# Eight buffers per choice and sixteen loads at once in the combine stage of a graph and mixture-of-experts kernel

## The diff under test

Each choice has eight buffers instead of two, and each unit a semaphore of its own for its loads. SyncE issues all sixteen loads one after the other without a wait. The loops are unrolled in all three engines, so that units have constant numbers and addresses. VectorE and ScalarE do the same operations on the same sizes; ScalarE still issues the store of a unit after its multiplications of the next.

```diff
             return outer.enter_context(nc.semaphore(name))
 
 
-        y = [[sb(f"f_y{k}{b}", [P, UNIT, D]) for b in range(2)] for k in range(CHOICES)]
-        y_in = [sem("f_y_in0"), sem("f_y_in1")]
+        y = [[sb(f"f_y{k}_{g}", [P, UNIT, D]) for g in range(UNITS)] for k in range(CHOICES)]
+        y_in = [sem(f"f_y_in{g}") for g in range(UNITS)]
         weighted = sem("f_weighted")
         added = sem("f_added")
         stored = sem("f_stored")
-        yt = rows_out[0:CHOICES * TOKENS, :].rearrange("(k p j v t) d -> k j v p t d", k=CHOICES, v=2, t=UNIT, p=P)
-        ot = out.rearrange("p (j v t) d -> j v p t d", v=2, t=UNIT)
-        Xu = X[:, :, :, :].rearrange("p (j v w) b (t d) -> p j v (w b t) d", v=2, w=2, t=TILES)
-        Wu = weights[:, :, :, :].rearrange("p (j v w) b (k t) -> p j v (w b) k t", v=2, w=2, t=TILES)
+        yt = rows_out[0:CHOICES * TOKENS, :].rearrange("(k p g t) d -> k g p t d", k=CHOICES, g=UNITS, t=UNIT)
+        ot = out.rearrange("p (g t) d -> g p t d", t=UNIT)
+        Xu = X[:, :, :, :].rearrange("p (g w) b (t d) -> p g (w b t) d", g=UNITS, t=TILES)
+        Wu = weights[:, :, :, :].rearrange("p (g w) b (k t) -> p g (w b) k t", g=UNITS, t=TILES)
 
         def weight(g, k, t):
 
-            return Wu[:, bass.ds(pair(g), 1), par(g), t // TILES, k, t % TILES:t % TILES + 1].rearrange("p a d -> p (a d)")
+            return Wu[:, g, t // TILES, k, t % TILES:t % TILES + 1]
 
         with nc.Block() as block:
             @block.sync
             def _(sp):
-                def body(at):
-                    if g := at(0):
-                        sp.wait_ge(added, count(g, UNIT + 1, back=2))
-                        for k in range(CHOICES):
-                            sp.dma_start(y[k][par(g)][:, :, :], yt[k, bass.ds(pair(g), 1), par(g)].rearrange("a p t d -> (a p) t d")).then_inc(y_in[par(g)], 16)
-
-                sweep(sp, 0, body, UNITS)
+                for g in range(UNITS):
+                    for k in range(CHOICES):
+                        sp.dma_start(y[k][g][:, :, :], yt[k, g]).then_inc(y_in[g], 16)
 
             @block.vector
             def _(dve):
-                def body(at):
-                    if g := at(0):
-                        dve.wait_ge(y_in[par(g)], 32 * pair(g) + 32)
-                        for t in range(UNIT):
-                            x = Xu[:, bass.ds(pair(g), 1), par(g), t, :].rearrange("p a d -> p (a d)")
-                            dve.scalar_tensor_tensor(out=x, in0=y[0][par(g)][:, t, :], scalar=weight(g, 0, t), in1=x,
-                                                              op0=ALU.mult, op1=ALU.add).then_inc(added, 1)
-                        dve.wait_ge(weighted, count(g, 1))
-                        dve.wait_ge(added, count(g, UNIT + 1, UNIT))
-                        x = Xu[:, bass.ds(pair(g), 1), par(g)].rearrange("p a t d -> p (a t d)")
-                        dve.tensor_tensor(x, x, y[1][par(g)][:, :, :].rearrange("p t d -> p (t d)"), ALU.add).then_inc(added, 1)
-
-                sweep(dve, 0, body, UNITS)
+                for g in range(UNITS):
+                    dve.wait_ge(y_in[g], 32)
+                    for t in range(UNIT):
+                        x = Xu[:, g, t, :]
+                        dve.scalar_tensor_tensor(out=x, in0=y[0][g][:, t, :], scalar=weight(g, 0, t), in1=x, op0=ALU.mult, op1=ALU.add).then_inc(added, 1)
+                    dve.wait_ge(weighted, g + 1)
+                    dve.wait_ge(added, (UNIT + 1) * g + UNIT)
+                    x = Xu[:, g].rearrange("p t d -> p (t d)")
+                    dve.tensor_tensor(x, x, y[1][g][:, :, :].rearrange("p t d -> p (t d)"), ALU.add).then_inc(added, 1)
 
             @block.scalar
             def _(act):
-                def body(at):
-                    if g := at(0):
-                        act.wait_ge(y_in[par(g)], 32 * pair(g) + 32)
-                        for t in range(UNIT):
-                            mul = act.activation(y[1][par(g)][:, t, :], y[1][par(g)][:, t, :], ACT.Copy, scale=weight(g, 1, t))
-                        mul.then_inc(weighted, 1)
-                    if g := at(1):
-                        act.wait_ge(added, count(g, UNIT + 1))
-                        act.dma_start(ot[bass.ds(pair(g), 1), par(g)].rearrange("a p t d -> (a p) t d"),
-                                      Xu[:, bass.ds(pair(g), 1), par(g)].rearrange("p a t d -> p (a t) d")).then_inc(stored, 16)
-
-                sweep(act, 1, body, UNITS)
-                act.wait_ge(stored, 16 * (UNITS))
+                def store(g):
+                    act.wait_ge(added, (UNIT + 1) * (g + 1))
+                    act.dma_start(ot[g], Xu[:, g]).then_inc(stored, 16)
+
+                for g in range(UNITS):
+                    act.wait_ge(y_in[g], 32)
+                    for t in range(UNIT):
+                        mul = act.activation(y[1][g][:, t, :], y[1][g][:, t, :], ACT.Copy, scale=weight(g, 1, t))
+                    mul.then_inc(weighted, 1)
+                    if g:
+                        store(g - 1)
+                store(UNITS - 1)
+                act.wait_ge(stored, 16 * UNITS)
 
 
 def program(nc, d, out):
```

## What the kernel has to compute

```python
def _L1_ffn_ref(x, ...):
    shared = gelu(x @ W1s + b1s) @ W2s + b2s
    rw = jax.nn.softmax(x @ Wr, axis=-1)
    topw, topi = jax.lax.top_k(rw, 2)
    topw = topw / jnp.sum(topw, axis=-1, keepdims=True)
    mask = jnp.sum(jax.nn.one_hot(topi, E) * topw[..., None], axis=-2)
    h = gelu(jnp.einsum('bsd,edf->bsef', x, W1p) + b1p)
    priv = jnp.einsum('bsef,efd->bsed', h, W2p) + b2p
    routed = jnp.einsum('bsed,bse->bsd', priv, mask)
    return shared + routed
...
x = x + _L1_ffn_ref(_layernorm(x, axis=-1), ...)
```

## Baseline

| what | value |
|---|---|
| time, median of three runs (lowest, highest) | 1509.43 us (1506.95, 1510.62) |
| the profiled execution's own time | 1510.48 us |
| its span | 1508.6 us |
| mean granted TensorE clock | 0.964 |
| issues of f_y<-rows_out (the loads of combine) | 16 of 512 KB, median 5.0 us to landing |
| issues of out<-X (its stores) | 8 of 512 KB, median 3.2 us to landing |
| bytes of the stage: loads, stores | 8.39 MB, 4.19 MB |

### One profiled run, no edit

The page is one execution under the profiler, slowest core; times in us unless marked ns, Lnnn a source line. Parts: engine busy times, 40 slices in busy tenths (PEclk is TensorE's granted clock), DMA queues, the critical chain, the costliest instruction groups (busy, mean ns, idle before and its releaser), DMA issues. The chain is left out here.

```text
span 1508.6 us, 40179 instructions
## 1 busy us (share of the span) xinstructions
PE 1356.5 (90%) x9480; PEld 1164.3 (77%) x9481; DVE 1115.2 (74%) x4493; ACT 999.9 (66%) x2901; POOL 562.5 (37%) x872
## 2 busy tenths in 40 slices
PE   4999979999779999999999999969999999999950
PEld 2777769999748877777787878868888899999940
DVE  5999965666699998989898999867778544444426
ACT  3666646666479999999999999945455344444434
POOL 5777821112312111111111110017777655555530
PEclk9999989999989999999999999989999999999985
DMA  6333310000021111111111110043111332222227
GB/s 233 109 97 89 84 46 2 0 0 0 7 54 33 26 26 27 25 26 25 27 30 31 30 25 19 2 141 79 49 51 50 81 94 71 70 70 70 72 88 278
DMA packets 75952, 88.28 MB, mean 59 GB/s; under 512 B 10294, under 2 KB 56246, under 8 KB 75702
## 3 DMA queue, kind: packets, MB, share of 16 engines
q1 hardware_dynamic: 64870, 63.74, 15.3%
q0 software_dynamic: 8704, 17.91, 3.5%
q10 hardware_dynamic: 2256, 5.37, 1.0%
HBM read 56.50 MB, written 24.20 MB: 53 GB/s over the span
## 5 line engine op out<-in xcount | busy, mean ns | idle before, releaser
L1147 PE MATMUL c_po<-c_V,big 128*128 128x128 f32 x2048 | 275.4, 277 | 4.6 <-DVE c_z L944 2.1
L1049 ACT ACTIVATE big<-big,c_shift 128x256 f32<-128x256 f32 x512 | 259.3, 516 | 0.0
L1147 PEld LDWEIGHTS c_po<-c_V,big 128*128 128x128 f32 x2048 | 248.6, 192 | 13.1 <-DVE c_z L944 7.0
L913 DVE CUSTOM_DVE_ANT_0 big<-c_pk,c_mask 128x256 f32<-128x256 f32 x512 | 206.9, 416 | 5.7 <-PEq L485 5.2
L944 DVE SCALAR_TENSOR_TENSOR c_z<-c_po,c_inv,c_z 128x128 f32<-128x128 f32 x448 | 155.8, 348 | 46.2 <-ACT big L1049 17.9
L920 DVE SCALAR_TENSOR_TENSOR big<-big 128x512 f32<-128x512 f32 x256 | 171.3, 679 | 1.9 <-PE c_pk L1105 0.9
L1035 ACT COPY big<-c_pe 128x512 f32<-128x512 f32 x256 | 149.0, 582 | 33.7 <-PE c_pe L112 32.5
L1008 POOL TENSOR_TENSOR c_ve<-c_mv,lneps 128x2 f32<-128x2 f32 x32 | 15.9, 498 | 404.8 <-DVE c_mv L970 404.8
L1313 POOL DMA_INDIRECT rows_out<-e_y,e_to x144 | 140.0, 972 | 57.4 <-issue 57.4
L112 PE MATMUL c_pe<-ident,big 128*128 128x128 f32 x1024 | 153.6, 273 | 0.0
L1352 PE MATMUL d_py<-e_W,e_hT 128*128 x1152 | 140.6, 275 | 0.8 <-issue 0.8
(11 more groups left out here) (249 smaller groups left out, 3053.4 us busy)
## 6 DMA issues: line engine op xcount, KB each, us to landing
e_xg<-rows_in SPq DMA_DIRECT2D x72, 129.0 KB
a_AT<-in_adjT SPq DMA_DIRECT2D x32, 256.0 KB, 2.8
big<-in_WrT SPq DMA_DIRECT2D x32, 256.0 KB, 2.7
c_AN<-in_adj SPq DMA_DIRECT2D x32, 256.0 KB, 2.7
f_y<-rows_out SPq DMA_DIRECT2D x16, 512.0 KB, 5.0
X<-in_x SPq DMA_DIRECT2D x8, 512.0 KB, 4.2
out<-X ACTq DMA_DIRECT2D x8, 512.0 KB, 3.2
c_queriesT<-c_qkT SPq DMA_DIRECT2D x32, 96.0 KB
```

Source lines behind the costliest of these rows:

```text
L913: dve.tensor_tensor_reduce(self.L[par(g)][:, t, h, :], self.p_k[h % 2][:, t * NODES:(t + 1) * NODES], self.mask[par(g)][:, t, :], 1.0, -3. ...
L1049: act.activation(self.E[par(g)][:, t, h, :], self.L[par(g)][:, t, h, :], ACT.Exp, bias=self.shift[par(g)][:, n:n + 1], accum_out=self.tota ...
L1147: mm = self.nc.tensor.matmul(self.p_o[i % 2][:, c:c + D], self.ET[w % 2][:, (2 * k + m) * P:(2 * k + m + 1) * P], self.V[par(g)][:, m, n % ...
```

## Forecast, written ahead of the run

VectorE's chain, with transfers close behind, was to bound the combine stage: 1466.96 + 8 x 3.44 + 0.3 + 3.4 = 1498.2 us, plus 1 us: span 1499.2, 9.4 less; 1509.43 - 9.4 = 1500.0 us, range 1496.8 to 1503.8.

## Timing with the edit

New time over old: 0.993, so faster.

The changed kernel takes 1498.12 us (median of four runs, 1496.93 to 1500.52), the kernel before beside it 1510.03 us (1506.95 to 1511.88). The ratio is 0.993, with a 95% interval of 0.9912 to 0.9948: some 11 us are gained, 0.7%. 1500.0 us was predicted, with a range of 1496.8 to 1503.8 us.

What follows compares the result with a forecast made beforehand.

Steps and rivals of the forecast that it cites:

- The stage lies on the path that sets the end: Combine stage: every load and store lies on the path that sets the end, as nothing else runs then.
- The sum: Combine stage: first landing 1466.96 + 8 x 3.44 + 0.3 us, then 3.4 us of store; with 1 us added, span 1499.2 us.
- The 56.1 us of idle engines: Combine stage before the change: time VectorE and ScalarE together sit idle for the loads.
- VectorE's chain afterwards: Combine stage: from the first landing at 1466.96 us, eight units of 3.44 us and 0.3 us for ScalarE, ending at 1494.8 us.
- The last store: End of the combine stage: after VectorE ends, the last store needs the same 3.4 us as before.
- The transfers keep up: Combine stage: at 392 GB/s all transfers take 32.1 us; the last unit, needed at about 1491 us, can land by 1492 us.
- the 1 us that was added to the sum for late loads: Combine stage: allowance for a last or first unit that lands late, giving a span of 1499.2 us.
- the plain sum: Combine stage: VectorE's end at 1494.8 us plus 3.4 us of store, 1498.2 us, without the allowance for late loads.
- The rival: Combine stage: sixteen queued loads share bandwidth, first unit whole only at 1484.4 us, time about 1516 us; chance of slower 0.03.
- the two limits: Combine stage: VectorE needs the last unit at about 1491 us, and the transfers can deliver it at 1492 us.

## Review

### Why the prediction was right

The main cause of the gain is the wait that went. With two buffers for each choice, the loads of a unit could start only when VectorE had finished the unit two before. Three times in the stage it then took 6.4 to 6.9 us until an engine could start on them, of which one unit's arithmetic hid 3.4, and VectorE sat idle for 3.24, 3.03 and 3.54 us: 9.8 of the 10.2 us that the stage lost. Unrolled code with two buffers and that wait kept takes as long as the kernel before (ratio 1.0001, 0.9989 to 1.0014), with the three holes of 3.1 us in its timeline; with eight buffers and no wait the ratio is 0.993 (0.9912 to 0.9948).

- **The stage lies on the path that sets the end, as nothing else runs then.** Right for the stage: from its first load issue to the end of the span it went from 47.4 to 37.2 us, and the span fell by 9.9 us. It was too much to say that every load and store lies on that path. In the kernel before, VectorE waited for the loads of four of the eight units, and only the last store sets the end. The sum did not use it. The 56.1 us of idle engines, which the prediction names but does not use either, include 30.2 us of waiting for the first unit (16.8 on ScalarE, 13.3 on VectorE), counted from the stage before.
- **VectorE's chain afterwards.** A unit was put at 3.44 us and measured 3.43. From the first issue to VectorE's end 33.6 us were forecast (1494.8 - 1461.19); it took 1495.30 - 1461.50 = 33.8. The first unit landed 6.0 us after the first issue, 0.2 us more than before. ScalarE was to stay one unit ahead; it did not. It starts the later units as they land, the last one at 1491.60 us and VectorE's at 1491.66, and VectorE then waited 0.23 us for it.
- **The last store.** It was put at 3.4 us and took 1498.7 - 1495.34 = 3.4.
- **The transfers keep up, just.** Right as to the mechanism, and a little too cautious in size. The bytes were right: from 1462 to 1492 us 8.39 MB of loads and 3.13 MB of stores moved, which is six stores. A rate of 392 GB/s was used; the full queue ran at 410 to 420 GB/s. The last unit was forecast to land at about 1492 us, 31 us after the first issue; it landed after 30.1. So the 1 us that was added to the sum for late loads measured some 0.4 us (0.2 at the first unit, 0.2 at the last), and the plain sum, 10.4 us off the span, was nearer to the measured 10.2 of the stage. The Trainium skill, "HBM Reference" (section "Specifications (TRN2)"), puts a core that streams alone at about 425 GB/s; the 420 GB/s of this trace come close to it. By that rate the 12.6 MB would take an estimated 29.6 us instead of the 32.1 of the prediction.
- **The rival: queued loads share the bandwidth, and the first unit is whole only when all are in.** It did not happen. In the changed kernel the first unit was in 6.0 us after the first issue and the last 30.1 us after it. With the arithmetic halved, so that each unit starts when it lands, the first three units of 1 MB landed 2.57 and 2.54 us apart, in the order of their issues. The Trainium skill, "DMA: Bandwidth & Descriptors" (section "Queues, rings and completion order"), says that each DMA engine takes the descriptors of one ring in order and goes round between the rings that have work; the trace agrees with the second as well. Once the stores of the changed kernel moved, they got every second packet (54 packets of stores beside 53 of loads from 1476 to 1477 us), and they landed in a median of 6.7 us instead of 3.2.
- **The predicted time.** 1500.0 us against 1498.12. The prediction of the time is a difference from a single median of the kernel before, 1509.43 us, which was 1510.03 beside the changed kernel. Of the difference of 1.9 us, 0.8 is the stage (9.4 us of gain forecast, 10.2 measured), mostly the caution about late loads; the rest lies within the scatter of the kernel's other stages, since the combine stage of six executions began between 1457.2 and 1461.5 us.

The forecast had the two limits lie close together, VectorE's need of the last unit at 1491 us and its landing at 1492. The runs bear this out: in the changed kernel VectorE starts the last unit 0.06 us after it has landed. With half of the weighted additions and multiplications left out the stage is 1.6 us shorter, with half of the load bytes left out 1.9 us, of 37.2. And three buffers for each choice give a stage of 39.4 us where two give 47.0 and eight 37.2.

### What to carry to other kernels

With n buffers, a load has the time of n - 1 units to land in: compare that with its time from wait to landing under the traffic that the stage will then have, which is more than it has now. Here two buffers gave 3.4 us for a load that needed 6.6. Three gave 6.9 us for loads that needed 6.4 us at first, but 9.2 once they queued behind others; even so the third buffer brought three quarters of what eight did. Before a faster stage is forecast, work out the next limit: the last unit landed 30.1 us after the first issue, and VectorE, with seven units of 3.43 us behind a first landing after 6 us, was ready for it after 30.2. So halving either the loads or the arithmetic alone gave less than 2 us more.

### What the runs showed of the hardware

Fourteen of SyncE's sixteen issues of a 512 KB load took 0.35 to 0.66 us apiece in the changed kernel, and the last two, issued with most of the others still in flight, 1.06 and 1.07. With half of the arithmetic the last took 1.20 us, with eight loads in all none took over 0.71, and with two buffers, where at most four loads are in flight, none over 0.67. That a full queue holds the issuing engine back fits these numbers, but it is not shown. It costs nothing here, as SyncE has no other work. For the issues of the changed kernel the trace has (durations in ns, min/median/max):

```profile
L1888 SPq DMA_DIRECT2D f_y<-rows_out x16: 349/437/1072, 1461.5 to 1469.8; - x16
```

The rate of loads alone was 1 MB every 2.57 and 2.54 us, 408 to 413 GB/s (the first units of the kernel with half of the arithmetic). With stores beside them it was as high at the end of the stage: 1.57 MB (a unit's loads and one store) every 3.74 us is 420 GB/s. It was lower while the stores set in, 370 GB/s from 1470 to 1475 us in the changed kernel with the DMA engines just as busy; why stays open.

A store that is issued behind many queued loads does not start at once. In the changed kernel the first store was issued at 1471.20 us and moved its first packet at 1475.34, 4.1 us later. In the kernel before, the first store was issued at 1470.70 us with no load in transfer and moved its first packet at 1471.55, after 0.85 us.
